# Attention and gated layer on eight cores: a new prologue order, two values as steps, unread products

## The chip, the cores and the metric

One Trainium2 chip, all eight cores, one sequence of 1024 tokens on each core. The metric is the device time of the slowest core in microseconds. No core exchanges data with another.

## The reference, cut to what matters

```python
xn  = layernorm(x) * gamma + beta                  # x: 1024 x 256 a core, float32
q, k, v = xn @ Wq + bq, xn @ Wk + bk, xn @ Wv + bv # 16 heads of 16
q, k = rope(q), rope(k)
p   = softmax(causal(q k^T / sqrt(16)))            # per head, 1024 x 1024
y   = layernorm(x + (x + (p v) @ Wo + bo))         # y1 in the kernel
x_prev = y shifted by one token
r   = sigmoid((mu_r * y + (1 - mu_r) * x_prev) @ Wr.T)
ka  = relu((mu_k * y + (1 - mu_k) * x_prev) @ Wk2.T) ** 2
out = layernorm(y + (y + r * (ka @ Wv2.T)))
```

## The kernel before, in words

**Prologue.** The tokens are handled in two halves of 512 (u = 0, 1), each of four tiles of 128. VectorE computes the statistics of the rows and normalises half 0; ScalarE normalises half 1. TensorE turns the normalised rows with transposes into two banks (`turn`), and ScalarE copies them out with gamma and beta (`turn_out`). TensorE then multiplies with the weights of k and q (`project`). VectorE multiplies the products with the cosine and sine tables and adds them (`products`, `rotate`). Each rotated value is written as a float16 high part (ScalarE, `high`) and a low part, the rest (VectorE for half 0, GpSimd for half 1). The rotary tables of half 1 are first scaled by GpSimd into `late_cos` and `late_sin`, for k and then for q. SP writes the parts to DRAM (`write_part`) and loads them back as stacks of 48 rows, by groups g of four heads (`load_stacks`). The values (`values`, one tile each, two matmuls, each recorded twice because of float32) are projected by TensorE and copied out by ScalarE (`values_out`). `WARM = 56` unread transposes run ahead of the first turn, while x is on its way. All these instructions stand in an order written out by hand, engine by engine.

**Steps.** After that every engine runs through one list, `STEPS`, which a planner (`attention_order`) makes when the kernel is built. There are twelve stages: three ranges of query tiles (0 to 4, 4 to 6, 6 to 8) times four groups of heads. In each stage a first pass computes scores for the row maxima (`max` on TensorE, L1274 and the mask L1282, and the reduction on VectorE, L907). The maxima are split, turned (`mturn`) and loaded into two further rows of the stack (`mload`). A second pass computes the scores again, turned and with the maximum subtracted (`weights`, L1297, and the exponential on ScalarE, L1070), and sums values with them (`pv`, L1364). Diagonal tiles are cut by GpSimd (`cut`). `osum`, `oturn` and `onorm` end a stage. The dense steps of the output projection and the gated layer follow by five groups e of tiles, `FEED`: three of two tiles, two of one (`aturn`, `oproj`, `yturn`, `kproj`, `rproj`, `kv`), and the last two groups have e = 3 and 4.

**The planner** goes through time with estimated durations. At each moment it picks for TensorE the first possible kind in `ORDER[mode]`: T a turn of maxima, 1 or 2 an item of the first or second pass, 11, 22 and 12 two items on the two halves of the array's rows, P a sum, D a dense step. A kind with an exclamation mark is possible only while the backlog of VectorE or ScalarE is below `HUNGRY` (single items: `STARVED`) or, for `D!`, when a dense step has waited for over `PATIENCE`. First-pass items and dense steps share four banks (`S1_BANKS`); second-pass items have three (`S2_BANKS`).

**Unread products.** While only first-pass steps have run (`SECOND_PASS`), `keep_awake` (L1311) adds two matmuls after each item, whose results nobody reads.

## Time and profile before

| | us |
|---|---|
| median of the two timed runs (195.35 and 195.98) | 195.66 |
| the profiled execution | 194.8 |
| span of its slowest core, core 0 | 193.1 |
| spans of the eight cores | 190.4 to 193.1 |
| TensorE, VectorE, ScalarE, GpSimd busy on core 0 | 175.6, 145.2, 119.8, 76.8 |

The span is the time from the first to the last instruction of a core; the profiled execution's own time holds what lies around it as well. Busy time does not say what binds: TensorE counts as busy while pipelined matmuls wait for each other. Two matmul records stand for one float32 matmul with 512 or 256 columns.

### The profile page before, as it was taken

The numbers are of one execution on the slowest core, as the hardware profiler recorded it, in microseconds if no ns is written. First come the engines' busy times: TensorE is split into PE (matmuls) and PEld (weight loads), VectorE is DVE, ScalarE is ACT, GpSimd is POOL, SyncE is SP. The second block draws the span as 40 slices with busy tenths as digits, with TensorE's granted clock in tenths as the row PEclk, the third lists the DMA queues.
The fourth block names the chain that finished last, engine by engine and source line by source line (L and its number), as shares of the span: only waits on it lengthen the run. The fifth ranks groups of instructions, "written<-read, shape, count | busy, mean of one in ns | idle before, by whom it ended". The sixth has DMA issues, their size and how long they took to land.

```text
span 193.1 us, 4869 instructions; the slowest of 8 cores (190.4 to 193.1 us)
## 1 busy us (share of the span) xinstructions
PE 175.6 (91%) x1740; PEld 103.1 (53%) x1740; DVE 145.2 (75%) x315; ACT 119.8 (62%) x256; POOL 76.8 (40%) x157
## 2 busy tenths in 40 slices
PE   6969999988999999999999998999999997878960
PEld 6934564754545444544454464455476544346950
DVE  0544999989999999999998997999970132338563
ACT  3063560340198797799689866999866468853412
POOL 3455680044325665763551305317040066223053
PEclk9987999999999999999999999999999999999997
DMA  4891635785132410000000000000000001100003
GB/s 135 177 331 35 198 101 195 176 228 201 58 104 65 125 45 0 4 4 0 8 1 3 0 4 0 4 0 6 0 5 1 0 2 58 54 3 0 2 0 109
DMA packets 12030, 11.79 MB, mean 61 GB/s; under 512 B 1285, under 2 KB 11494, under 8 KB 12006
## 3 DMA queue, kind: packets, MB, share of 16 engines
q1 hardware_dynamic: 12006, 11.48, 20.4%
q8 instruction: 14, 0.23, 0.5%
q14 instruction: 10, 0.08, 0.1%
HBM read 7.09 MB, written 4.19 MB: 58 GB/s over the span
## 4 chain that ended last, share of the span: by engine, by line
PE 60%; DVE 21%; POOL 5%; issue 4%; DMA 3%; ACT 3%; SPq 1%; POOLq 0%; DVEq 0%; ACTq 0%
DVE mx L907 17%; PE bank L1364 15%; PE bank L1157 12%; PE bank L1274 8%; PE bank L1149 8%; PE bank L1297 6%; DMA w_q<-in_wq 3%; PE bank L1407 3%; PE bank L1373 2%; POOL z L769 2%; PE bank L1282 2%; POOL rdev L652 2%; DVE stats L797 1%; PE bank L1398 1%; PE bank L1385 1%
## 5 line engine op out<-in xcount | busy, mean ns | idle before, releaser
L1070 ACT ACTIVATE probs<-bank 128x512 f32<-128x512 f32 (+2 forms) x160 | 79.4, 555 | 25.3 <-PE bank L1297 24.3
L907 DVE TENSOR_REDUCE mx<-bank 128x1 f32<-128x512 f32 (+3 forms) x160 | 89.8, 629 | 3.2 <-PE bank L1282 1.5
L1274 PE MATMUL bank<-k_stack,q_stack 48*128 48x512 f16 (+3 forms) x192 | 48.6, 328 | 3.0 <-DVE mx L907 0.8
L1364 PE MATMUL bank<-probs,v_padded 128*32 128x256 f32 (+2 forms) x640 | 45.9, 368 | 2.0 <-POOL probs L731 0.8
L1297 PE MATMUL bank<-q_stack,k_stack 50*128 50x256 f16 (+3 forms) x288 | 46.3, 273 | 0.2 <-issue 0.2
L1274 PEld LDWEIGHTS bank<-k_stack,q_stack 48*128 48x128 f16 x192 | 15.7, 93 | 32.1 <-issue 16.4
L731 POOL TENSOR_SCALAR_AFFINE_SELECT probs<-probs 128x512 f32<-128x512 f32 x32 | 20.7, 647 | 27.6 <-ACT probs L1070 27.6
L1282 PE MATMUL bank<-mask 64*128 64x128 f16 (+1 forms) x192 | 22.8, 216 | 0.0
L1364 PEld LDWEIGHTS bank<-probs,v_padded 128*32 128x32 f32 x640 | 14.1, 108 | 14.3 <-issue 11.2
L1297 PEld LDWEIGHTS bank<-q_stack,k_stack 50*128 50x128 f16 x288 | 15.9, 94 | 5.6 <-issue 5.3
L1282 PEld LDWEIGHTS bank<-mask 64*128 64x128 f16 x192 | 15.1, 95 | 2.6
L980 DVE SCALAR_TENSOR_TENSOR z<-r_sb,bank 128x512 f32<-128x512 f32 (+1 forms) x5 | 2.8, 566 | 11.9 <-PE bank L1157 11.9
L769 POOL TENSOR_TENSOR z<-z,y 128x512 f32<-128x512 f32 x3 | 3.8, 1271 | 18.1 <-DVE z L980 18.1
L1149 PE MATMUL bank<-xnT,w_k 128*128 128x512 f32 x16 | 9.0, 716 | 1.9 <-ACT xnT L1002 1.9
L1173 PE MATMUL bank<-ident 128*128 128x128 f32 x56 | 8.7, 332 | 1.6 <-POOL ident L676 1.6
L1093 ACT ACTIVATE mturn<-bank 8x256 f16<-8x256 f16 (+1 forms) x12 | 5.2, 434 | 7.5 <-PE bank L1344 7.5
L1311 PE MATMUL bank<-k_stack,q_stack 48*128 48x512 f16 x52 | 9.6, 375 | 0.0
L652 POOL TENSOR_TENSOR rdev<-vare,exponent 128x2 f32<-128x2 f32 (+2 forms) x12 | 9.0, 750 | 1.0
L1173 PEld LDWEIGHTS bank<-ident 128*128 128x128 f32 x56 | 8.4, 177 | 1.6 <-POOL ident L676 1.6
L1029 ACT ACTIVATE v_padded<-bank 128x256 f32<-128x256 f32 x8 | 3.1, 383 | 9.7 <-PE bank L1157 9.7
L649 POOL TENSOR_SCALAR vare<-mv 128x2 f32<-128x2 f32 (+2 forms) x12 | 2.5, 206 | 16.6 <-DVE mv L802 16.3
L1157 PE MATMUL bank<-w_o,atT 128*128 128x256 f32 x32 | 8.0, 392 | 0.4 <-ACT atT L1111 0.3
(123 smaller groups left out, 248.5 us busy)
## 6 DMA issues: line engine op xcount, KB each, us to landing
k_stack<-k_parts SPq DMA_DIRECT2D x16, 96.0 KB, 2.7
q_stack<-q_parts SPq DMA_DIRECT2D x16, 96.0 KB, 2.9
k_parts<-parts_k SPq DMA_DIRECT2D x4, 256.0 KB, 3.3
q_parts<-parts_q SPq DMA_DIRECT2D x4, 256.0 KB, 2.8
out<-zo SPq DMA_DIRECT2D x3, 256.0 KB, 2.2
x_sb<-in_x SPq DMA_DIRECT2D x2, 256.0 KB, 3.8
x_sb<-in_x SPq DMA_DIRECT2D x1, 512.0 KB, 7.7
cos_sb<-in_cos SPq DMA_DIRECT2D x2, 256.0 KB, 6.9
```

The costliest lines, as they stand in the source:

```text
L652: pool.tensor_tensor(rdev[:, n, 0:tiles], vare[:, n, 0:tiles], exponent[:, 0:tiles], ALU.pow)\
L731: pool.affine_select(out=tile, in_=tile, compare_op=ALU.is_ge, fill=0.0, base=0, pattern=[[0, HG], [1, P]], channel_multiplier=-1).then_in ...
L907: dve.tensor_reduce(mx[:, n % 2, half, at:at + tiles * (number - 1) + 1:tiles], bank[:, 0:number * w].rearrange("p (h w) -> p h w", h=numb ...
L1070: act.activation(probs[:, U % RING, heads[0]:heads[-1] + 1:2, 0:w], banks[S2_BANKS[slot]][:, 0:w * len(heads)] .rearrange("p (h t) -> p h ...
L1149: ins = pe.matmul(bank[:, :], w_sb[n][:, k, c * P:(c + 1) * P], xnT[:, u, k, :], start=(k == 0), stop=(k == KC - 1))
L1157: ins = pe.matmul(bank[:, t * D:(t + 1) * D], src[:, k, t * P:(t + 1) * P], w_sb[w][:, k, :], start=(k == 0), stop=(k == KC - 1))
L1173: pe.transpose(banks[S2_BANKS[2]][:, 0:P], ident[:, :], ident[:, :])
L1274: ins = pe.matmul(banks[S1_BANKS[slot]][:, k * w:(k + 1) * w], q_st[base:base + STACK, pair, t * P:(t + 1) * P], k_st[base:base + STACK, p ...
L1282: ins = pe.matmul(area[:, :, w - P + j * HALF:w], mask[base:base + HALF, 0, j, :], mask[base:base + HALF, 1, j, j * HALF:].unsqueeze(1) .t ...
L1297: ins = pe.matmul(banks[S2_BANKS[slot]][:, k * w:(k + 1) * w], k_st[base:base + STACK + SHIFT, pair, j * P:(j + 1) * P], q_st[base:base + ...
L1311: ins = pe.matmul(banks[bank][:, :], q_st[base:base + STACK, 0, 0:P], k_st[base:base + STACK, 0, 0:CH], start=True, stop=True, skip_group_ ...
L1364: ins = pe.matmul(banks[ACC][VW * h:VW * (h + 1), o + part * w:o + (part + 1) * w], v_pad[:, j, g * HG + h, :], probs[:, U % RING, h, part ...
```

## The change: what it does

- GpSimd makes the late tables of q only once the low parts of q are made.
- The writes of q's parts of half 0, and the first group's loads of q's stack, are issued by ScalarE; SP keeps the rest. The helpers are now `write_part(queue, ...)` and `load_stack(queue, ...)`.
- The two banks of turned rows of half 0 are copied out one by ScalarE, one by VectorE, under separate semaphores.
- The values of tiles 6 and 7 leave the prologue and become the steps `value` (TensorE) and `valueout` (ScalarE) in the first pass's banks; a sum with those tiles waits for them.
- Unread transposes: 20 at the start, 28 once x is loaded, 3 behind the turn, 3 ahead of the first step. Unread products of 512 columns: two ahead of each `oturn` after the last sum, four ahead of `aturn` 3, two ahead of `yturn` 3.
- The planner has new starting times, thresholds and orders.

```diff
@@ -66,18 +66,21 @@
-WARM = 56
-EARLY_BANKS = (S1_BANKS[2], ACC, DENSE, S2_BANKS[2], ACC, DENSE, S2_BANKS[2], DENSE)
+WARM, WARM_LOADED, WARM_TURNED, WARM_STACKS = 20, 28, 3, 3
+EARLY_BANKS = (S1_BANKS[2], ACC, DENSE, S2_BANKS[2], ACC, DENSE)
+VALUES = range(len(EARLY_BANKS), NT)
 EARLY = 3
-HUNGRY, STARVED, PATIENCE = 1.1, 0.27, 4.3
+HUNGRY, STARVED, PATIENCE = 2.23, 0.4, 3.0
 FIRST, LAST = ("split", "klow", "qlow", "mload"), ("x2",)
-ORDER = {"S": ("12!", "T", "22!", "1!", "2!", "11!", "D!", "P", "12", "D"),
-         "P": ("T", "12!", "11!", "P", "22!", "D!", "1!", "12", "D", "2!"),
-         "D": ("22!", "D!", "T", "12!", "11!", "1!", "2!", "P", "D", "12")}
+ORDER = {"S": ("T", "22!", "12!", "11!", "1!", "2!", "12", "D!", "P", "D"),
+         "P": ("T", "12!", "22!", "11!", "2!", "1!", "P", "D!", "12", "D"),
+         "D": ("T", "22!", "1!", "2!", "P", "11!", "12!", "D!", "12", "D")}
@@ -118,14 +121,14 @@
 READ_BY = {"oturn": "onorm", "aturn": "atT", "oproj": "y", "yturn": "y1T", "kproj": "relu", "rproj": "gate",
-           "kv": "ff"}
+           "kv": "ff", "value": "valueout"}
     issue, mode, array = START, "S", [START, START]
-    free = dict.fromkeys(("DVE", "ACT", "POOL", "SP"), START)
+    free = {"DVE": START + 1.0, "ACT": START + 1.0, "POOL": START, "SP": START + 3.0}
     stacks = [[START + 1.0 * g for g in range(NG)], [1e9] * NG]
@@ -159,12 +162,13 @@
     landing = {"mload": 2.4, "write": 2.2, "stack": 2.8}
-    chains = [[START + 30 + 8 * e, [(("x2", e), "POOL", 1.0 * (FEED[e][1] - FEED[e][0]))]] for e in range(NE)]
+    chains = [[START, [(("value", t), "PE", 0.86), (("valueout", t), "ACT", 0.4)]] for t in VALUES]
+    chains += [[START + 30 + 8 * e, [(("x2", e), "POOL", 1.0 * (FEED[e][1] - FEED[e][0]))]] for e in range(NE)]
     chains += [[START + 4.0, [(("klow", 0), "POOL", 1.3), (("klow", 1), "POOL", 1.3), (("write", "k", 1, 1), "SP", 1.0)]],
                [START + 9.0, [(("write", "q", 1, 0), "SP", 1.0)]]]
-    written = set()
+    written, valued = set(), [START] * len(EARLY_BANKS) + [1e9] * len(VALUES)
...
@@ -229,6 +235,7 @@
         sums = (piece < len(PIECES) and cut.get(PIECES[piece][0], 1e9) <= now
+                and valued[UNITS[PIECES[piece][0]][1]] <= now
                 and (PIECES[piece] != (FIRST_UNIT[UNITS[PIECES[piece][0]][0]], 0) or acc_free <= now))
@@ -355,7 +362,10 @@
-SECOND_PASS = min(i for i, s in enumerate(STEPS) if s[0] in ("weights", "pv", *READ_BY))
+LAST_SUM = max(i for i, s in enumerate(STEPS) if s[0] == "pv")
+AWAKE = {"oturn": 2, "aturn": 4, "yturn": 2}
+SECOND_PASS = min(i for i, s in enumerate(STEPS) if s[0] in ("weights", "pv"))
...
@@ -549,6 +560,25 @@
+        def write_part(queue, n, u, part):
+            made = (s_high, s_low)[part][n]
+            kept, which = (q_dram, QPART) if n == "q" else (k_dram, KPART)
+            held = [s for s in range(SLOTS) if which[s] == part]
+            step = held[1] - held[0] if len(held) > 1 else 1
+            for c in range(2):
+                queue.wait_ge(made, 2 * u + c + 1)
+                queue.dma_start(kept[u, held[0]:held[-1] + 1:step, c].rearrange("s p t -> p s t"),
+                                parts[n][:, u, part, c].unsqueeze(1).to_broadcast([P, len(held), CH]))\
+                     .then_inc(s_written[u], 16)
+        def load_stack(queue, n, u, g, odd):
+            stack, kept = (q_st, q_dram) if n == "q" else (k_st, k_dram)
+            pairs = slice(g * GP, (g + 1) * GP)
+            queue.dma_start(stack[odd * HALF:odd * HALF + STACK, pairs, tokens(u)],
+                            kept[u].rearrange("s c (r h o) t -> o (s c r) h t", h=PAIRS, o=2)[odd, :, pairs, :])\
+                 .then_inc(s_stack[u][g], 16)
         with nc.Block() as block:
@@ -561,27 +591,6 @@
                     sp.dma_start(sin_sb[:, tokens(u)], sin[:, tokens(u)]).then_inc(s_table[u], 16)
-                def write_part(n, u, part):
-                    made = (s_high, s_low)[part][n]
-                    kept, which = (q_dram, QPART) if n == "q" else (k_dram, KPART)
-                    held = [s for s in range(SLOTS) if which[s] == part]
-                    step = held[1] - held[0] if len(held) > 1 else 1
-                    for c in range(2):
-                        sp.wait_ge(made, 2 * u + c + 1)
-                        sp.dma_start(kept[u, held[0]:held[-1] + 1:step, c].rearrange("s p t -> p s t"),
-                                     parts[n][:, u, part, c].unsqueeze(1).to_broadcast([P, len(held), CH]))\
-                          .then_inc(s_written[u], 16)
-                def load_stacks(u, g):
-                    pairs = slice(g * GP, (g + 1) * GP)
-                    sp.wait_ge(s_written[u], WRITTEN)
-                    for odd in range(2):
-                        rows_of = slice(odd * HALF, odd * HALF + STACK)
-                        for stack, kept in ((k_st, k_dram), (q_st, q_dram)):
-                            sp.dma_start(stack[rows_of, pairs, tokens(u)],
-                                         kept[u].rearrange("s c (r h o) t -> o (s c r) h t", h=PAIRS, o=2)[odd, :, pairs, :])\
-                              .then_inc(s_stack[u][g], 16)
@@ -602,16 +611,23 @@
                     load_weight(n)
-                for n, part in (("k", 0), ("k", 1), ("q", 0), ("q", 1)):
-                    write_part(n, 0, part)
+                for part in range(2):
+                    write_part(sp, "k", 0, part)
+                sp.wait_ge(s_written[0], WRITTEN)
                 for g in range(NG):
-                    load_stacks(0, g)
+                    for odd in range(2):
+                        for n in "kq" if g else "k":
+                            load_stack(sp, n, 0, g, odd)
                 for step in STEPS:
                     if kind == "write":
-                        write_part(*step[1:])
+                        write_part(sp, *step[1:])
                     elif kind == "stack":
-                        load_stacks(*step[1:])
+                        sp.wait_ge(s_written[1], WRITTEN)
+                        for odd in range(2):
+                            for n in "kq":
+                                load_stack(sp, n, *step[1:], odd)
                     elif kind == "mload":
@@ -710,6 +726,9 @@
                     sigma = scale[:, 0:1] if n == "q" else scale[:, 1:2]
+                    if n == "q":
+                        pool.wait_ge(s_low["q"], 2)
                     for table, dst in ((cos_sb, late_cos[n]), (sin_sb, late_sin[n])):
@@ -860,6 +879,10 @@
                 normalise(NORM0, 0, x_sb[:, 0:CT], xn, CT, s_mv0, s_rdev0, s_xn)
+                dve.wait_ge(s_vectors, 16)
+                dve.wait_ge(s_turned, KC)
+                dve.tensor_scalar(xnT[:, 0, KC - 1, :], banks[(ACC, DENSE)[KC - 1]][:, :], col[:, GAMMA, KC - 1:KC],
+                                  col[:, BETA, KC - 1:KC], ALU.mult, ALU.add).then_inc(s_xnTv, 1)
                 dve.wait_ge(s_x[2], 16)
@@ -996,11 +1019,11 @@
             def _(act):
-                def turn_out(u):
-                    for k in range(KC):
+                def turn_out(u, which):
+                    for k in which:
                         act.wait_ge(s_turned, KC * u + k + 1)
                         act.activation(xnT[:, u, k, :], banks[(ACC, DENSE)[k]][:, :], ACT.Identity,
-                                       bias=col[:, BETA, k:k + 1], scale=col[:, GAMMA, k:k + 1]).then_inc(s_xnT, 1)
+                                       bias=col[:, BETA, k:k + 1], scale=col[:, GAMMA, k:k + 1]).then_inc(s_xnT[u], 1)
@@ -1039,21 +1062,25 @@
                 act.wait_ge(s_vectors, 16)
-                turn_out(0)
+                turn_out(0, range(KC - 1))
                 act.wait_ge(s_turned, KC)
                 high("k", 0)
-                turn_out(1)
+                turn_out(1, range(KC))
                 act.wait_ge(s_bias, 1)
                 high("q", 0)
-                for t in range(2, CT):
-                    values_out(t)
-                for t in range(CT, NT):
+                write_part(act, "q", 0, 0)
+                values_out(2)
+                write_part(act, "q", 0, 1)
+                act.wait_ge(s_written[0], WRITTEN)
+                for odd in range(2):
+                    load_stack(act, "q", 0, 0, odd)
+                for t in range(3, len(EARLY_BANKS)):
                     values_out(t)
@@ -1105,11 +1132,17 @@
                             act.wait_ge(s_written[1], WRITTEN)
-                            act.wait_ge(s_values, NT)
+                            for t in VALUES:
+                                act.wait_ge(*filled(("value", t)))
                         if e in BEFORE:
                            .then_inc(s1_read[S1_SLOT["aturn", e][0]], 1)
+                    elif kind == "valueout":
+                        t = step[1]
+                        act.wait_ge(*filled(("value", t)))
+                        act.activation(v_pad[:, t, :, 0:DH], bank_of(("value", t))[:, 0:D].rearrange("p (h d) -> p h d", h=H),
+                                       ACT.Identity).then_inc(s1_read[S1_SLOT["value", t][0]], 1)
                     elif kind == "y1T":
@@ -1169,10 +1202,19 @@
                 pe.wait_ge(s_ident, 1)
-                for _ in range(WARM):
-                    pe.transpose(banks[S2_BANKS[2]][:, 0:P], ident[:, :], ident[:, :])
+                def unread(number):
+                    for _ in range(number):
+                        pe.transpose(banks[S2_BANKS[2]][:, 0:P], ident[:, :], ident[:, :])
+                unread(WARM)
+                pe.wait_ge(s_x[0], 16)
+                pe.wait_ge(s_x[1], 16)
+                unread(WARM_LOADED)
                 turn(0)
-                pe.wait_ge(s_xnT, KC)
+                unread(WARM_TURNED)
+                pe.wait_ge(s_xnT[0], KC - 1)
+                pe.wait_ge(s_xnTv, 1)
                 pe.wait_ge(s_w["k"], 16)
@@ -1196,7 +1238,7 @@
                 values(0)
-                pe.wait_ge(s_xnT, 2 * KC)
+                pe.wait_ge(s_xnT[1], KC)
                 for t in range(1, 3):
@@ -1206,11 +1248,13 @@
                 pe.wait_ge(s_biasout, 1)
-                for t in range(3, NT):
+                for t in range(3, len(EARLY_BANKS)):
                     values(t)
                 pe.wait_ge(s_mul["k"], 4)
-                pe.wait_ge(s_valuesout, NT)
+                pe.wait_ge(s_valuesout, len(EARLY_BANKS))
+                unread(WARM_STACKS)
@@ -1314,10 +1358,19 @@
-                begun = set()
+                def stay_awake(number):
+                    for _ in range(number):
+                        pe.matmul(banks[S2_BANKS[0]][:, :], ident16[:, :], mask[:, :, :, :].rearrange("p a b n -> p (a b n)"),
+                                  start=True, stop=True, skip_group_check=True)
+                begun, after_sums = set(), False
                     kind = step[0]
+                    if after_sums and kind in AWAKE and (kind == "oturn" or step[1] == EARLY):
+                        stay_awake(AWAKE[kind])
+                    after_sums = after_sums or step == STEPS[LAST_SUM]
                     if kind in ("max", "weights"):
@@ -1355,7 +1408,8 @@
                         if part == 0:
-                            pe.wait_ge(s_valuesout, j + 1)
+                            if j in VALUES:
+                                pe.wait_ge(*read(("value", j)))
                             for slot, made in weights_made(U):
@@ -1365,6 +1419,9 @@
                         ins.then_inc(s_pv, 1)
+                    elif kind == "value":
+                        u, at = divmod(step[1], CT)
+                        rows_times(opened(step), xnT[:, u, :, at * P:(at + 1) * P], "v", 1).then_inc(fill_done(step), 1)
                     elif kind == "oturn":
```

## Rows read from the trace of the kernel before

**Rows 1.** Cores of the run: span, mean granted clock of TensorE

```profile
core 0: 193.1 us, clock 0.985
...
core 1: 190.4 us, clock 0.997
...
core 3: 192.3 us, clock 0.994
...
core 6: 191.9 us, clock 0.994
```

**Rows 2.** VectorE's timeline, first row maxima, cores 0, 1, 3: start, length

```profile
39.44 3.07 DVE L907 TENSOR_REDUCE mx<-bank 128x2 f32<-128x256 f32 x6 [1.00 <-PE bank L1282]
...
36.69 5.79 DVE L907 TENSOR_REDUCE mx<-bank 128x2 f32<-128x256 f32 x11 [1.01 <-PE bank L1282]
...
38.61 3.53 DVE L907 TENSOR_REDUCE mx<-bank 128x2 f32<-128x256 f32 x7 [1.75 <-PE bank L1282]
```

**Rows 3.** TensorE's timeline, turn and first projections, cores 0, 1, 3, 6

```profile
13.06 5.40 PE L1149 MATMUL bank<-xnT,w_k 128*128 128x512 f32 x8 [1.86 <-ACT xnT L1002]
...
12.00 3.70 PE L1149 MATMUL bank<-xnT,w_k 128*128 128x512 f32 x8 [1.49 <-ACT xnT L1002]
...
13.18 3.70 PE L1149 MATMUL bank<-xnT,w_k 128*128 128x512 f32 x8 [1.16 <-ACT xnT L1002]
...
11.43 1.09 PE L1143 MATMUL bank<-ident,xn 128*128 128x128 f32 x8 [1.73 <-DVE xn L811]
...
13.68 3.70 PE L1149 MATMUL bank<-xnT,w_k 128*128 128x512 f32 x8 [1.16 <-ACT xnT L1002]
```

**Rows 4.** Windows: busy of PE, PEld, DVE, ACT, POOL, PEclk, DMA; cores 0, 6

```profile
14.00:15.00 1.00, 1.00 (x3) 0.48 (x2) 0.00 (x0) 0.00 (x0) 0.85 (x3) 0.50 0.27 101
...
14.00:15.00 1.00, 1.00 (x3) 0.38 (x2) 1.00 (x4) 0.00 (x0) 0.85 (x4) 1.00 0.51 187
```

**Rows 5.** Timeline of core 0, rotations on VectorE, a late table on GpSimd

```profile
19.94 0.69 DVE L828 TENSOR_TENSOR rot_k<-mulc,muls 128x512 f32<-128x512 f32 x1
...
25.04 1.49 POOL L714 TENSOR_TENSOR late_sin_q<-sin_sb,scale 128x512 f32<-128x512 f32 x1
...
24.66 0.97 DVE L828 TENSOR_TENSOR rot_q<-mulc,muls 128x512 f32<-128x512 f32 x1
...
25.56 1.52 DVE L829 TENSOR_TENSOR rot_q<-muls,mulc 128x512 f32<-128x512 f32 x1
```

**Rows 6.** Timelines: core 0's turned rows and first products, core 3's late values

```profile
11.58 1.43 ACT L1002 ACTIVATE xnT<-bank,col 128x512 f32<-128x512 f32 x2
...
16.80 0.75 DVE L822 SCALAR_TENSOR_TENSOR mulc<-bank,col,cos_sb 128x512 f32<-128x512 f32 x1 [3.95 <-PE bank L1149]
...
32.40 4.48 PE L1157 MATMUL bank<-w_v,xnT 128*128 128x256 f32 x20
```

**Rows 7.** Core 3: SP's issues, first scores, landing of q_stack's transfers

```profile
27.63 1.99 SPq L572 DMA_DIRECT2D q_parts<-parts_q  x4
...
32.33 0.33 SPq L582 DMA_DIRECT2D k_stack<-k_parts  x1
...
38.14 0.27 PE L1274 MATMUL bank<-k_stack,q_stack 48*128 48x128 f16 x2 [1.26 <-ACT v_padded L1029]
...
DMA to landing us min/median/max: 2.4/3.5/4.1
```

**Rows 8.** Windows of 10 us on core 0, columns as in the windows above

```profile
40.00:50.00 10.00, 9.18 (x115) 5.37 (x111) 9.88 (x20) 1.53 (x3) 4.67 (x7) 1.00 0.58 177
...
130.00:140.00 10.00, 10.00 (x142) 5.17 (x139) 10.00 (x20) 9.10 (x21) 3.83 (x8) 1.00 0.01 3
```

**Rows 9.** Core 0: a window and two rows of TensorE's timeline

```profile
150.00:185.00 35.00, 30.58 (x234) 19.48 (x233) 13.88 (x42) 20.46 (x44) 11.40 (x22) 1.00 0.05 16
...
40.14 0.59 PE L1311 MATMUL bank<-k_stack,q_stack 48*128 48x512 f16 x3
...
171.58 0.80 PE L1385 MATMUL bank<-ident,oattn 128*128 128x128 f32 x4 [0.83 <-DVE oattn L930]
```

5 lines of the change are left out of this document (4 added, 1 removed).

## The prediction

> **What bounds the kernel now.** The view of the cores comes first, since the time is that of the slowest core [rows 1]: core 0 has 193.1 us and the lowest clock, core 1 has 190.4 and the highest. The profiled execution took 194.8 us, so 1.7 us lie outside its span; the median of the two timed runs is 195.66, 0.9 above it. I make the sum against 194.8.
>
> Next, the timeline of VectorE, to find when each core computes its first row maximum, which ends the prologue (load, normalise, project, rotate, write the parts out, load the stacks) [rows 2]. Span minus that start is 193.1 - 39.44 = 153.7 on core 0, 190.4 - 36.69 = 153.7 on core 1 and 192.3 - 38.61 = 153.7 on core 3. The same order of steps runs behind different prologues and takes the same time. So a microsecond won in the prologue of the slowest core is one at the end, and the whole difference between the cores is made in the first 40 us.
>
> Why they differ is in TensorE's timeline and windows. Core 0 runs the first eight records of the projections in 5.40 us, core 1 in 3.70 [rows 3]; core 0's granted clock there is 0.50, which is 1.2 GHz, and core 6's is 1.00, 2.4 GHz [rows 4]. TensorE had stood 1.86 us on core 0 while the turned rows were copied out, but core 6 stood 1.73 before the turn and 1.16 behind it and kept its clock. An idle time makes the drop possible, and does not decide it alone. The other cores lose through late loads of x: core 6 starts these products at 13.68.
>
> Behind the prologue, windows of 10 us show VectorE 9.88 and TensorE 9.18 busy in the first one, and both at 10.00 near 130 us [rows 8]. First the row maxima bind, later TensorE has no room either, and the last part is a chain of dense steps.
>
> **The change part by part.** Core 0 without its clock loss would have a span of 193.1 - 1.7 = 191.4, so cores 3 and 6, at 192.3 and 191.9, are the ones to follow.
>
> *Turned rows by two engines.* ScalarE's two copies take 1.43 us together [rows 6]; TensorE waits 1.16 us for them on core 6 [rows 3]. With one copy on each engine the wait is one copy of 0.7 and a signal. VectorE gets one more instruction of about 0.7 us ahead of its second set of statistics; it later idles 3.95 us for the projection on core 0 [rows 6], and on core 6 it waits for x anyway, so that is hidden. With less cover it would cost its 0.7. Gain between 0 and 0.7; I take 0.4.
>
> *Unread products in TensorE's gaps.* 20 + 28 ahead of the turn and 3 behind it, for 56 ahead. They fill at most 0.3 us behind the turn, and the 28 now begin only when x has landed. On the slowest cores, which kept their clock, they gain nothing; on a core as core 0 they save 5.40 - 3.70 = 1.7. They can lose the same 1.7 where the 28 end early and the gap ahead of the turn grows. I take that no core loses its clock, because core 6 kept it with gaps of 1.73 and 1.16; the other end stays in the range.
>
> *Tables later.* GpSimd now makes q's late tables behind q's low parts, so VectorE rotates q alone. Rotating k with GpSimd quiet took 0.69 an instruction; rotating q beside the late tables took 0.97 and 1.52 [rows 5]. That is 0.28 + 0.83 = 1.1 us. All of it lies on VectorE's path. The tables (1.04 to 1.49 each) come out two or so microseconds before the products that read them, and those read one operand from PSUM. If they came late, the second half of q would wait about 1. Gain 1.1, bounds 0 and 1.5 (if the instructions behind the rotations lose to GpSimd now as the first rotation did). The row fits the Trainium skill, page "SBUF — State Buffer", section "Who interferes with whom": an instruction of VectorE with both inputs in SBUF contends with a GpSimd instruction that reads SBUF. By that rule the moved tables run free beside products with a PSUM input and also disturb nothing there, which keeps the whole gain.
>
> *Two values moved into the order of steps.* Ten matmuls (20 records) of late values take 4.48 us, 0.87 a tile with its tail [rows 6], so TensorE is ready 2 x 0.87 = 1.7 earlier. The copies of the last values go too; three unread transposes (0.3, as eight took 1.09 [rows 3]) come in. ScalarE's high parts of the second half follow the last value, so they and the writes of half 1 move up by as much. In the steps, two products of 0.87 and two copies come in. The planner can take them from the start, after a patience of 3.0, in the stretch where TensorE still has 0.8 us of idle and works off unread products too [rows 8]. Cost 0 there, 1.7 if they fall where TensorE is full, nothing below zero, as no wait is taken away; I take 0.
>
> *Queries' DMAs on ScalarE's queue.* On core 3 SP ends its last write of q at 29.62 and starts the stack loads at 32.33, 2.7 later; four issues then make up the first group, 0.5 each as the four writes took 1.99, and TensorE opens the scores at 38.14, 1.26 late [rows 7]; landing has a median of 3.5 and a maximum of 4.1. With two queues the first group costs two issues a queue, 1.0 less. Against it: ScalarE's program now writes q high, copies value 2, writes q low and then stands until all parts have landed; behind it are the copies of values 3 to 5, which TensorE needs only at the end. That is some 0.5 of added delay for the last write. There is a rule against this part: the Trainium skill, page "DMA: Bandwidth & Descriptors", section "Issuing engines are not separate DMA queues", says that a second issuing engine saves only the time of issuing. The trace leaves just that 1.0 to save. By the rule the part gives 0.5 net. Bounds from the landings: up to 1.6 if they came at the shortest 2.4 in place of 3.5, and a loss of 0.6 at the longest 4.1 beside no saving; I take 0.5.
>
> *The sum* for core 3. TensorE: the late values ended near 36.9; minus 0.4, minus 1.7, plus 0.8 for the last copy and its signals (0.5) and the transposes (0.3) gives 35.6 [rows 6]. VectorE's rotation minus 0.4 and 1.1 is ahead of that. Stacks: 38.1 minus 0.4, minus 0.9 (q's low parts wait for ScalarE's high parts, which move a little less than VectorE's rotations do), minus 0.5 net is 36.3. Core 6's products start at 13.68 and core 3's at 13.18 [rows 3], 0.5 apart, so its TensorE gives 36.1. What ends last is therefore the stack loads on one core and TensorE on another, both at 36.1 to 36.3, and the first maximum follows 0.5 behind (38.61 behind 38.14), at 36.7. Span 36.7 + 153.7 = 190.4, with 1.7 outside 192.1.
>
> *Unread products near the end.* Two ahead of the last turn of sums, four ahead of the turn for e = 3, two ahead of the next. Three such products took 0.59 us, so 0.2 to 0.3 each; four fit the 0.83 that TensorE waits ahead of its turn [rows 9]. The clock there is 1.00 already, so nothing is gained; cost 0 to 0.9, I take 0.1. That gives 192.2.
>
> *The order of steps.* Mixed pairs now go ahead of sums and dense steps, both backlogs may reach 2.23, and overdue dense steps rank lower. The trace has no row for this. Bounds: TensorE idled 35.0 - 30.6 = 4.4 of the 35 us up to 185 [rows 9], of which I let 3 be winnable; and one group's dense work pushed behind the last exponentials costs about 5 (worked out below). I take 0, nearest to the full windows of [rows 8].
>
> **The rivals.** *The order packs the end better.* For it: TensorE still waits 0.8 ahead of dense steps near the end [rows 9]. Against: it is full for most of the time. 2 to 3 us less, 189.6.
>
> *The prologue gives half.* The clock falls on a late core (up to 1.7 back), or the last write of q waits on ScalarE behind a copy and stacks land at the 4.1 of the slowest row. The slowest core with either stands 1.3 to 1.7 higher: 193.7. For it: one of eight cores dropped before, and the gap ahead of the turn may grow.
>
> *Not what it says.* Order costs what the prologue wins: two values at 0.87 each in a full stretch and unread products 0.9, 2.6 in all of 2.7 won. About 194.8.
>
> *Slower.* The order postpones dense work. If the k, r and v products of one two-tile group (three times two tiles, each at the 0.87 of a tile of values) go behind the last exponentials, where neither ScalarE nor VectorE has other work, 5.2 us come back on top of 192.2: 197.4, above the profiled 194.8 and the median of 195.66; a second such group gives 202.6. It decides as soon as more than 2.7 us of TensorE's work moves there without filling an idle time.
>
> **How the numbers follow.** Forecast 192.2, from 191.1 to 193.2, chance 0.46. Better end 189.6: 0.22. Half a prologue 193.7: 0.19. Not what it says 194.8: 0.06. Slower 197.4: 0.07. Leaving out about 0.1 at each end, the range is 189.3 to 195.3. Two per cent, about what a measurement tells from no change here, is 191.75 below and 199.6 above: the first rival (0.22) and a good third of the forecast's own range (0.18) are faster by over 2%, 0.40; 0.03 of the slow rival lies beyond the upper bound; 0.57 between.
>
> **What would show it.** Right: the first maximum on the slowest core near 36.7, both rotations of q at 0.69, clock 1.00 from 13 to 17 us on all cores, values 6 and 7 before 50 us, and span minus first maximum at 153.7 again. If that difference is not 153.7, the order of steps did it, in either direction. A stack landing last on every core would make ScalarE's queue the step that failed; a clock of 0.50 near 13 us on a late core, the unread products.

## The result and the profile after

| | before | after |
|---|---|---|
| median over the runs, us | 195.51 (20 runs) | 197.14 (21 runs) |
| the profiled execution, us | 194.8 | 197.67 |
| median span over cores and runs (before: its runs beside the experiments) | 192.1 | 193.8 |
| median of the slowest span of a run (before: the same) | 193.3 | 195.3 |

The ratio is 1.0075, interval 1.0052 to 1.0097: about 0.75% slower, less than 2% but outside the uncertainty. Left out of the ratio are the runs with a disturbed die (211 to 214 us, in both kernels) and four more of the changed kernel, of 198.5 to 199.7 us, in each of which one or two cores took 196.7 to 198.0. The forecast was 192.2 with a range up to 195.3, so the range misses too.

The view of the cores of the changed kernel, against [rows 1]:

```profile
core 0: 195.1 us, clock 0.988
core 1: 195.4 us, clock 0.988
core 2: 193.9 us, clock 0.995
core 3: 193.9 us, clock 0.994
core 4: 193.8 us, clock 0.991
core 5: 195.9 us, clock 0.987
core 6: 195.0 us, clock 0.980
core 7: 193.1 us, clock 0.989
```

All eight are longer than most were before, also cores 2 and 3, whose clock is as high as any. Two things are to be separated, as in the prediction: when a core computes its first row maximum, and what follows. The timeline of VectorE of the changed kernel (start, length, tile), first row maxima of cores 0, 1, 3 and 5, against [rows 2]:

```profile
38.06 2.11 DVE L930 TENSOR_REDUCE mx<-bank 128x2 f32<-128x256 f32 x4
...
38.50 2.11 DVE L930 TENSOR_REDUCE mx<-bank 128x2 f32<-128x256 f32 x4 [0.31 <-PE bank L1326]
...
36.40 2.11 DVE L930 TENSOR_REDUCE mx<-bank 128x2 f32<-128x256 f32 x4
...
37.41 0.76 DVE L930 TENSOR_REDUCE mx<-bank 128x2 f32<-128x256 f32 x2 [1.22 <-PE bank L1326]
```

Span minus this start is 195.1 - 38.06 = 157.0 on core 0, 195.4 - 38.50 = 156.9 on core 1, 193.9 - 36.40 = 157.5 on core 3 and 195.9 - 37.41 = 158.5 on core 5. It was 153.7 on each core of [rows 2]. The prediction said that if this constant changed, the order of steps did it. It changed by 3.1 to 3.3 us on five of the eight cores, by 3.8 and 4.1 on cores 3 and 2, and by 4.8 on core 5; the 3.2 of core 1 is followed below.

The starts themselves fall in two sets. TensorE's timeline of the changed kernel, the first eight projection records of cores 0, 1, 3 and 6, against [rows 3]:

```profile
12.78 5.37 PE L1182 MATMUL bank<-xnT,w_k 128*128 128x512 f32 x8 [0.70 <-ACT xnT L1025]
...
13.01 5.40 PE L1182 MATMUL bank<-xnT,w_k 128*128 128x512 f32 x8 [2.28 <-ACT xnT L1025]
...
12.96 3.67 PE L1182 MATMUL bank<-xnT,w_k 128*128 128x512 f32 x8 [0.69 <-ACT xnT L1025]
...
13.01 5.40 PE L1182 MATMUL bank<-xnT,w_k 128*128 128x512 f32 x8 [2.05 <-ACT xnT L1025]
```

Three cores of eight ran these at 1.2 GHz, where one did before. The profiles of e1 to e4, e8, e10 and e11 below have the same unread transposes and the same copies up to here, and in them it is four cores of 56, none or one in each, so three is a high count for this placing. On the cores that kept 2.4 GHz and whose stacks were in time, the first maximum stands 36.40 - 12.96 = 23.44 behind the projections' start; before it was 24.69 at the least [rows 2, 3]. Those cores reach it between 36.13 and 36.99, around the 36.7 forecast for the slowest.

Core 5 kept its clock through the projections and lost it later. Its TensorE timeline and windows (busy of PE, PEld, DVE, ACT, POOL; PEclk; DMA share; GB/s) in the changed kernel:

```profile
36.92 0.29 PE L1318 MATMUL bank<-k_stack,q_stack 48*128 48x128 f16 x4 [1.16 <-DMA q_stack<-q_parts]
...
38.00:39.00 1.00, 1.00 (x12) 0.68 (x10) 0.23 (x2) 0.00 (x0) 0.31 (x1) 0.50 1.09 220
```

TensorE waited 1.16 us for q's stack, and its clock was 0.50 at 38 us, while its DMA engines were busy all the time.

Then what follows the first maximum. VectorE's and TensorE's timelines of core 3 in the changed kernel, the last rotation, the first maxima and the two values:

```profile
35.73 0.69 DVE L848 TENSOR_TENSOR rot_q<-muls,mulc 128x512 f32<-128x512 f32 x1
36.40 2.11 DVE L930 TENSOR_REDUCE mx<-bank 128x2 f32<-128x256 f32 x4
39.93 14.62 DVE L930 TENSOR_REDUCE mx<-bank 128x1 f32<-128x384 f32 x28 [1.42 <-PE bank L1326]
...
37.54 1.99 PE L1190 MATMUL bank<-w_v,xnT 128*128 128x256 f32 x8
```

VectorE has four reductions, then stands 1.42 us while TensorE makes both values. It is the engine that binds there [rows 8].

Part 5 of the page (group, count, busy, mean ns, idle time just before and its releaser), the row maxima, in the changed kernel:

```profile
L930 DVE TENSOR_REDUCE mx<-bank 128x1 f32<-128x512 f32 (+3 forms) x160 | 90.5, 630 | 10.4 <-PE bank L1326 5.1
```

The same 160 reductions at the same 0.63 us, with 10.4 us of idle time before them. The kernel before has 3.2 there, and e3 below, which keeps its list of steps, 3.9.

### The profile page after: what moved, and what is told of

The parts are those of the page before. It is cut to its first block, busy times and chain, and to the rows that moved or that the text cites. A ratio compares the mean times of both kernels' runs of the same rounds, so it can differ in the third digit from the quotient of the medians.

```text
span 195.9 us, 4857 instructions; the slowest of 8 cores (193.1 to 195.9 us)
## 1 busy us (share of the span) xinstructions
PE 179.6 (92%) x1746; PEld 102.4 (52%) x1746; DVE 145.9 (74%) x316; ACT 119.0 (61%) x255; POOL 75.5 (39%) x157
## 4 chain that ended last, share of the span: by engine, by line
PE 61%; DVE 13%; DMA 8%; POOL 6%; ACT 4%; issue 4%; SPq 1%; POOLq 0%; ACTq 0%; DVEq 0%
PE bank L1418 17%; PE bank L1190 11%; PE bank L1318 11%; DVE mx L930 8%; PE bank L1341 8%; DMA w_q<-in_wq 3%; PE bank L1464 3%; DMA q_stack<-q_parts 3%; PE bank L1326 3%; PE bank L1430 2%; POOL rdev L668 2%; DMA q_parts<-parts_q 2%; DVE stats L816 2%; DVE y L964 1%; PE bank L1355 1%
## 5 line engine op out<-in xcount | busy, mean ns | idle before, releaser
L930 DVE TENSOR_REDUCE mx<-bank 128x1 f32<-128x512 f32 (+3 forms) x160 | 90.5, 630 | 10.4 <-PE bank L1326 5.1
L1318 PE MATMUL bank<-k_stack,q_stack 48*128 48x512 f16 (+3 forms) x192 | 46.5, 331 | 3.0 <-DVE mx L930 1.6
L1341 PE MATMUL bank<-q_stack,k_stack 50*128 50x256 f16 (+3 forms) x288 | 45.0, 273 | 0.6 <-ACT probs L1097 0.4
L750 POOL TENSOR_SCALAR_AFFINE_SELECT probs<-probs 128x512 f32<-128x512 f32 x32 | 20.2, 637 | 33.4 <-ACT probs L1097 31.9
L1318 PEld LDWEIGHTS bank<-k_stack,q_stack 48*128 48x128 f16 x192 | 14.6, 94 | 31.0 <-issue 16.0
L1341 PEld LDWEIGHTS bank<-q_stack,k_stack 50*128 50x128 f16 x288 | 15.1, 94 | 9.2 <-issue 7.9
L1003 DVE SCALAR_TENSOR_TENSOR z<-r_sb,bank 128x512 f32<-128x512 f32 (+1 forms) x5 | 2.9, 573 | 10.4 <-PE bank L1190 10.4
L1355 PE MATMUL bank<-k_stack,q_stack 48*128 48x512 f16 x52 | 10.2, 410 | 0.0
L1182 PE MATMUL bank<-xnT,w_k 128*128 128x512 f32 x16 | 7.3, 599 | 1.4 <-ACT xnT L1025 1.4
L1190 PE MATMUL bank<-w_v,xnT 128*128 128x256 f32 x32 | 8.1, 403 | 0.0
```

The costliest lines, as they stand in the source:

```text
L750: pool.affine_select(out=tile, in_=tile, compare_op=ALU.is_ge, fill=0.0, base=0, pattern=[[0, HG], [1, P]], channel_multiplier=-1).then_in ...
L930: dve.tensor_reduce(mx[:, n % 2, half, at:at + tiles * (number - 1) + 1:tiles], bank[:, 0:number * w].rearrange("p (h w) -> p h w", h=numb ...
L1182: ins = pe.matmul(bank[:, :], w_sb[n][:, k, c * P:(c + 1) * P], xnT[:, u, k, :], start=(k == 0), stop=(k == KC - 1))
L1190: ins = pe.matmul(bank[:, t * D:(t + 1) * D], src[:, k, t * P:(t + 1) * P], w_sb[w][:, k, :], start=(k == 0), stop=(k == KC - 1))
L1318: ins = pe.matmul(banks[S1_BANKS[slot]][:, k * w:(k + 1) * w], q_st[base:base + STACK, pair, t * P:(t + 1) * P], k_st[base:base + STACK, p ...
L1341: ins = pe.matmul(banks[S2_BANKS[slot]][:, k * w:(k + 1) * w], k_st[base:base + STACK + SHIFT, pair, j * P:(j + 1) * P], q_st[base:base + ...
```

## The experiments

e1 to e4 were measured together, then e5 to e8, then e9 to e12, each group with the kernel before in it, against which its ratios stand. A difference of some tenths of a per cent between two groups is weaker than one inside a group. "Distance" is span minus first row maximum. "Last sum" is the copy of the last `osum` (ScalarE) minus the first maximum: 130.2 before, 133.1 after.

**e1, the old order with the values as steps.** The changed kernel with the old lists and thresholds.

```diff
-HUNGRY, STARVED, PATIENCE = 2.23, 0.4, 3.0
+HUNGRY, STARVED, PATIENCE = 1.1, 0.27, 4.3
...
-    free = {"DVE": START + 1.0, "ACT": START + 1.0, "POOL": START, "SP": START + 3.0}
+    free = dict.fromkeys(("DVE", "ACT", "POOL", "SP"), START)
```
(`ORDER` as before too.)

> The changed kernel with the planner's orders, thresholds and starting times of the kernel before; the two values stay steps. In the changed kernel the last copy of sums comes 133.1 us behind the first row maximum, against 130.2 before. Theory A (two causes: the values hold TensorE while VectorE has no maxima left, 1.5 us; the new order costs the other 1.4): this kernel stands at 131.5 to 132 and gains about 1 us. Theory B (all of it is the order): 130.2 and 3 us gained. Theory C (all of it is the values, wherever they stand): 133, nothing gained.

Measured: 208.74 us, ratio 1.0685 (1.0634 to 1.0736), distance 205.7 - 36.10 = 169.6 on core 0. Neither number was near. With the old lists the planner puts the two values elsewhere and every later choice shifts; the estimate that the planner itself makes of the end rises from 154.7 to 165.8 us behind its start. A window of core 0 (columns as above) shows TensorE with a gap of 1 us in 5 and a lower clock (0.69), where TensorE of the kernel before was full from 130 to 140 us [rows 8]:

```profile
136.00:141.00 5.00, 4.03 (x37) 1.59 (x39) 3.81 (x7) 3.94 (x9) 0.84 (x2) 0.69 0.00 0
```

So the two edits don't add up in this planner, and the order can't be judged with the values as planned steps.

The planner's estimate was there for every list before anything ran, and it ranks them all rightly: 154.7 us for the list of before, 156.3 for that of e2, 157.1 for that of the changed kernel and 165.8 for this one. Measured from the first row maximum to the end, in the median of the eight cores, they took 153.7, 156.0, 157.0 and 169.

**e2, the new order with all eight values in the prologue.**

```diff
-EARLY_BANKS = (S1_BANKS[2], ACC, DENSE, S2_BANKS[2], ACC, DENSE)
+EARLY_BANKS = (S1_BANKS[2], ACC, DENSE, S2_BANKS[2], ACC, DENSE, S2_BANKS[2], DENSE)
```

> The changed kernel with all eight values in the prologue again, new orders and thresholds kept. First row maximum 1.7 us later than with the change on a core of the same kind, since TensorE has two more tiles of 0.87 us. From there to the last copy of sums: theory A 131.5 (only the order's cost left), so the time stays within 0.5 us of the changed kernel; theory B 133 and 1.5 us slower; theory C 130.2 and 1.3 us faster.

Measured: 196.70 us, ratio 1.0073 (1.0045 to 1.0102); core 3's distance is 195.4 - 39.11 = 156.3. The last sum is at 131.6: half of the 2.9 us went with the values, half stayed with the order. The time hardly moved against the changed kernel (ratio 1.0073 for 1.0075), since the values stand in the prologue again: on cores at full clock the first maximum is 25.2 to 25.5 us behind the projections, in place of 23.4 to 23.8.

**e3, the changed prologue alone.** e2 with the old lists and thresholds of e1 and `AWAKE = {}`; `STEPS` is then item by item that of before.

> The changed prologue alone: values in the prologue, orders, thresholds and starting times of before (the list of steps is then that of before), no unread products near the end. From the first row maximum to the last copy of sums 130.2 as before by every theory. First row maximum on cores that keep their clock 1 to 1.5 us earlier than before. Time: 193.5 to 194.5 if the clock falls as seldom as before, 195 and more if the prologue's unread products let it fall on more cores (three of eight in the changed kernel's profile against one before).

Measured: 194.49 us, ratio 0.9968 (0.9935 to 1.0000), distances 153.4 to 154.0, last sum at 130.1. The constant is back, which clears everything of the prologue from the blame for the 3.2 us. In time e3 is 2.2 us below e2, which differs from it by the new list and the unread products near the end alone: the list costs more in time than the 1.5 us at the last sum (131.6 for 130.1).

The first maximum was expected 1 to 1.5 us earlier than before, and this missed: it stands 25.16 to 25.48 behind the projections, against 24.69 to 25.54 before on the cores at full clock. VectorE's timeline of core 3 in e3:

```profile
37.84 4.59 DVE L930 TENSOR_REDUCE mx<-bank 128x2 f32<-128x256 f32 x9 [1.73 <-PE bank L1326]
```

VectorE has finished its rotations and waits 1.73 us for TensorE, which still makes values 6 and 7: the first maximum stands 37.84 - 12.67 = 25.17 behind the projections. The other parts of the prologue had to be tried where that wait is gone (e8).

The last copies of sums (ScalarE's timeline) on core 3 in the changed kernel, in e2 and in e3 set the three apart:

```profile
169.49 0.36 ACT L1128 ACTIVATE osum<-bank 128x256 f32<-128x256 f32 x1
```
```profile
170.68 0.36 ACT L1128 ACTIVATE osum<-bank 128x256 f32<-128x256 f32 x1
```
```profile
167.90 0.38 ACT L1128 ACTIVATE osum<-bank 128x256 f32<-128x256 f32 x1
```

Minus the first maxima at 36.40, 39.11 and 37.84 these are 133.1, 131.6 and 130.1. And the last row maxima of the list on core 3 (VectorE's timeline), of the changed kernel and of e3, show how the order differs:

```profile
139.66 6.26 DVE L930 TENSOR_REDUCE mx<-bank 128x1 f32<-128x384 f32 x11
```
```profile
134.03 4.86 DVE L930 TENSOR_REDUCE mx<-bank 128x1 f32<-128x512 f32 x8
```

With the old list VectorE is through with its maxima 134.03 + 4.86 - 37.84 = 101.1 us behind the start of the first; in the changed kernel it needs 139.66 + 6.26 - 36.40 = 109.5, and in e2 108.0. What hangs on the last maxima comes later.

**e4, the changed kernel without the unread products near the end.**

```diff
-AWAKE = {"oturn": 2, "aturn": 4, "yturn": 2}
+AWAKE = {}
```

> The changed kernel without the unread products around the last dense steps. From the last copy of sums to the end the changed kernel takes 0.3 us longer than the kernel before. If those products are the reason, this kernel is 0.3 us (0.2 to 0.5) faster and its clock near the end stays at 1.00; if they keep the clock up there, it is slower by 0.5 or more.

Measured: 197.21 us, ratio 1.0102 (1.0059 to 1.0146); the median span over cores is 194.3 against 193.8 of the changed kernel. Windows of core 3, first without, then with the unread products:

```profile
171.00:174.00 3.00, 2.64 (x8) 2.00 (x9) 0.94 (x3) 0.77 (x2) 1.03 (x1) 0.50 0.02 5
174.00:177.00 3.00, 3.00 (x9) 2.37 (x8) 1.74 (x5) 0.00 (x0) 0.75 (x2) 0.50 0.00 0
```
```profile
171.00:174.00 3.00, 2.76 (x14) 1.81 (x13) 1.54 (x5) 0.66 (x2) 1.04 (x1) 1.00 0.03 5
174.00:177.00 3.00, 2.80 (x13) 1.93 (x12) 2.86 (x9) 0.59 (x1) 1.63 (x4) 1.00 0.00 0
```

With this list, the unread products hold the clock on that core. They are not the loss. In the runs that enter the ratios, the granted clock of a core is below 0.98 on 22 of 48 cores without them and on none of 128 with them. They don't hold it everywhere: in e12, which has them too, three of eight cores fell there (core 4 to 0.57 from 168 to 171 us). In e3, with the old list and without them, all eight cores have 1.00 from 168 to 186.

**e5 and e6, how many unread transposes, and where.** e3 with the old 56 at the start and none behind x or the turn (e5), and with 20, 40 behind x and 8 behind the turn (e6). Where none stand behind x (e5, e9, e12), TensorE's two waits for x ahead of them are gone as well.

```diff
-WARM, WARM_LOADED, WARM_TURNED, WARM_STACKS = 20, 28, 3, 3
+WARM, WARM_LOADED, WARM_TURNED, WARM_STACKS = 56, 0, 0, 3      # e5
+WARM, WARM_LOADED, WARM_TURNED, WARM_STACKS = 20, 40, 8, 3     # e6
```

> Changed prologue alone (values in the prologue, old list of steps), and also the old unread transposes: 56 at the start, none behind the landing of x or behind the turn. If the new placing of these products lets the clock fall on more cores, fewer cores take 5.4 us for the first eight projection records here and the time is 0.5 to 1 us below that of the changed prologue alone (194.5). If the new placing helps as it was forecast to, this kernel is up to 1 us slower. If neither, the same within 0.3%.

> Changed prologue alone with the gaps filled: 20 transposes at the start, 40 in place of 28 once x has landed, 8 in place of 3 behind the turn. If idle time around the turn is what lets the clock fall, no core takes 5.4 us for the first eight projection records (all 3.7), and the slowest core comes out 0.5 to 1 us earlier. If the clock falls all the same, the cause is another. The cost is at most 0.3 us where the transposes reach into the turn.

Measured: e5 194.16 us, ratio 0.9965 (0.9946 to 0.9983); e6 194.53, ratio 0.9974 (0.9952 to 0.9996). Neither profile has a core at 5.4 us in the first projections. The three placings can't be told from each other by these times, so no gain of the new placing is shown. The first projections of core 0 in e5 (TensorE's timeline), where nothing stands between them and the turn:

```profile
12.41 3.67 PE L1182 MATMUL bank<-xnT,w_k 128*128 128x512 f32 x8 [1.02 <-ACT xnT L1025]
```

The wait with two copying engines is 1.02 us, against 1.16 with one before [rows 3]. The 0.69 of the changed kernel is shorter only because three unread transposes stand in the wait.

**e7, one engine for the turned rows.** e3 with both banks copied by ScalarE.

```diff
-                turn_out(0, range(KC - 1))
+                turn_out(0, range(KC))
...
-                pe.wait_ge(s_xnTv, 1)
```

> Changed prologue alone, with both banks of turned rows of half 0 copied out by ScalarE as before. By the forecast's step this is 0.4 us slower (wait behind the turn 1.16 in place of 0.7) on cores whose ScalarE was free in time. If on the late cores ScalarE is held by the squares of the weights (wait of 2 us in either kernel), the loss on those is the one copy, 0.7.

Measured: 195.41 us, ratio 1.0010 (0.9983 to 1.0037), next to 0.9965 and 0.9974 of e5 and e6. The first projections of cores 0 and 3 in e7 (TensorE's timeline) and core 0's first maximum (VectorE's):

```profile
13.16 5.13 PE L1179 MATMUL bank<-xnT,w_k 128*128 128x512 f32 x8 [0.97 <-ACT xnT L1022]
...
12.24 5.40 PE L1179 MATMUL bank<-xnT,w_k 128*128 128x512 f32 x8 [1.60 <-ACT xnT L1022]
...
39.78 10.85 DVE L927 TENSOR_REDUCE mx<-bank 128x2 f32<-128x256 f32 x21 [2.13 <-PE bank L1322]
```

Three of eight cores ran these eight records at 5.13 to 5.40 us, at the low clock. The second engine is worth 0.9 to 1.2 us in time against e6 and e5, and about 0.8 (0.4% of 195) against e3. The wait explains 0.14 of it; the three cores at the low clock have 193.2 to 193.5 us in this profile and the other five 190.2 to 192.3. That the second engine keeps the clock up is not shown by one profile.

**e8, the values as steps where VectorE has work in hand.** e3 with values 6 and 7 put into the old list by hand, one behind eight items of the first pass and one behind twelve, in place of the unread products there.

```diff
 STEPS, PARTNER = attention_order()
+for _t, _after in ((6, ("max", 0, 7)), (7, ("max", 0, 11))):
+    _i = STEPS.index(_after) + 1
+    STEPS[_i:_i] = [("value", _t), ("valueout", _t)]
+QUIET = [("max", 0, 6), ("max", 0, 7), ("max", 0, 10), ("max", 0, 11)]   # no unread products behind these
```

> Changed prologue and the old list of steps, with the two values put into it by hand, apart from each other, behind the eighth and the twelfth item of the first stage, in place of unread products there. If the values cost 1.5 us only because they came together while VectorE had two pairs of maxima in hand, the distance from the first maximum to the last copy of sums is 130.2 to 130.5 and the time 1.2 to 1.7 us below the changed prologue alone. If they cost what they take on TensorE wherever they stand, it is 131.5 and the gain nothing.

Measured: 194.60 us, ratio 0.9982 (0.9951 to 1.0013). Timelines of core 3 in e8, VectorE, a value on TensorE, the last sum:

```profile
35.74 3.99 DVE L932 TENSOR_REDUCE mx<-bank 128x2 f32<-128x256 f32 x8
39.97 15.84 DVE L932 TENSOR_REDUCE mx<-bank 128x1 f32<-128x512 f32 x30 [0.23 <-PE bank L1328]
...
38.39 1.13 PE L1192 MATMUL bank<-w_v,xnT 128*128 128x256 f32 x4
...
166.27 0.38 ACT L1130 ACTIVATE osum<-bank 128x256 f32<-128x256 f32 x1
```

In place of 1.42 us, VectorE waits 0.23. The first maximum is 23.4 to 23.8 behind the projections, as in the changed kernel, and the last sum at 166.27 - 35.74 = 130.5, against 133.1: the values as steps cost 0.4 at the last sum here, 1.5 in the changed kernel. Two things differ between those, not one: the values stand apart and later, and the unread products behind four items are gone (three such products take 0.59 us [rows 9]). How much of the 1.1 comes from the place alone was not tried. The median span over cores fell to 190.4 (e3: 191.5). But the slowest core of a run has a median of 192.8 (e3: 192.6), and in its profile core 4 ran the first projections in 5.40 us. The typical core won 1.1 us and the time did not.

The granted clock of a core was below 0.98 on 13 of 80 cores in the runs of e8 that enter its ratio, with spans of 192.5 to 193.9, and on none of 96 in e3, which has the same unread transposes. At which time these cores lost their clock is not on record.

**e9, e8 with other unread transposes.** 56 at the start, none behind x, 8 behind the turn.

```diff
-WARM, WARM_LOADED, WARM_TURNED, WARM_STACKS = 20, 28, 3, 3
+WARM, WARM_LOADED, WARM_TURNED, WARM_STACKS = 56, 0, 8, 3
```

> The kernel with the values put in by hand, and unread transposes 56 at the start and 8 behind the turn (none behind the landing of x). The core median should stay at the 190.4 of the kernel with values by hand. If its slow cores (slowest core 192.8 in the median of its runs) come from the clock falling around the turn, the slowest core is now near 191.4 and the time 193.0 to 193.4, 1% under the kernel before. If they come from late stacks, it stays at 194.5.

Measured: 193.34 us, ratio 0.9925 (0.9905 to 0.9945), below both kernels and outside the interval, though less than 2% under the one before. The first projections of cores 0, 1 and 2 in e9 (TensorE's timeline):

```profile
12.49 3.68 PE L1184 MATMUL bank<-xnT,w_k 128*128 128x512 f32 x8
...
11.39 3.67 PE L1184 MATMUL bank<-xnT,w_k 128*128 128x512 f32 x8
...
11.99 3.70 PE L1184 MATMUL bank<-xnT,w_k 128*128 128x512 f32 x8 [0.56 <-ACT xnT L1027]
```

All eight cores have 3.67 to 3.70; the slowest core of a run has a median of 191.6 at nearly the same median core (190.5), and none of 48 cores has a clock below 0.98. That the unread transposes did this is not shown: e11 below, measured together with e9 and with the transposes of e8, has 193.41 us and one core of 40 below 0.98.

**e10, the late tables early.** e8 with q's late tables made right behind k's.

```diff
-                    if n == "q":
-
-                        pool.wait_ge(s_low["q"], 2)
```

> The kernel with the values put in by hand, but q's late tables made right behind k's. The forecast's step says that VectorE's rotations of q then take 0.97 and 1.52 in place of 0.69 each, and that the first maximum comes 1.1 us later. The rival: VectorE has slack before the first maximum (in the changed prologue alone it waits 1.7 us for TensorE there); with two values less on TensorE that slack is gone or nearly, so 0 to 1.1 is lost; 0.5 us or more slower speaks for the step.

Measured: 195.52 us, ratio 1.0030 (1.0010 to 1.0050), 0.5% or 0.9 us above e8, which was measured in another group. VectorE's and GpSimd's timelines of core 3 in e10, then of core 3 in e8:

```profile
22.63 0.97 DVE L846 TENSOR_TENSOR rot_q<-mulc,muls 128x512 f32<-128x512 f32 x1
23.00 1.49 POOL L732 TENSOR_TENSOR late_sin_q<-sin_sb,scale 128x512 f32<-128x512 f32 x1
23.52 1.52 DVE L847 TENSOR_TENSOR rot_q<-muls,mulc 128x512 f32<-128x512 f32 x1
...
35.52 0.69 DVE L846 TENSOR_TENSOR rot_q<-mulc,muls 128x512 f32<-128x512 f32 x1
35.71 3.07 POOL L689 TENSOR_TENSOR parts_k<-rot_k,parts_k 128x512 f16<-128x512 f32 x2 [9.49 <-ACT parts_k L1047]
36.12 1.65 DVE L847 TENSOR_TENSOR rot_q<-muls,mulc 128x512 f32<-128x512 f32 x1
37.69 0.41 DVE L929 TENSOR_REDUCE mx<-bank 128x2 f32<-128x256 f32 x1
```
```profile
35.05 0.69 DVE L850 TENSOR_TENSOR rot_q<-muls,mulc 128x512 f32<-128x512 f32 x1
35.26 2.61 POOL L689 TENSOR_TENSOR parts_k<-rot_k,parts_k 128x512 f16<-128x512 f32 x2 [5.68 <-ACT parts_k L1050]
```

The rotations of half 0 take 0.97 and 1.52 us beside the late tables again, as in [rows 5]. The last rotation of half 1 takes 1.65, where it takes 0.69 in e8; by then the tables are long made, and what runs beside it is GpSimd's low part of k. In e8 the rotation begins 0.2 us ahead of that instruction, here 0.4 behind it. The first maximum stands 37.69 - 12.75 = 24.94 behind the projections, 1.5 later than in e8. On two cores of like start (core 1 here, core 6 in e8) the low part of k starts at 35.80 and 35.83, the last rotation at 36.21 and 35.62. So the tables bring the last rotation 0.6 us later, and because it then meets GpSimd, it takes 0.96 longer.

**e11, all of q's DMAs on SP.** e8 with the writes and the first loads of q's stack back on SP.

```diff
-                write_part(act, "q", 0, 0)
                 values_out(2)
-                write_part(act, "q", 0, 1)
-                act.wait_ge(s_written[0], WRITTEN)
-                for odd in range(2):
-                    load_stack(act, "q", 0, 0, odd)
```

> The kernel with the values put in by hand, with all writes and stack loads issued by SP again. The forecast's step gives the second queue 0.5 us where stacks land last. If so, more cores wait for the stacks ahead of the first scores, and the time is 0.3 to 0.8 us longer. If the transfers' own length rules (5 us from issue to landing on the slowest core of the changed kernel) and not the issuing, the time is the same within 0.3%.

Measured: 193.41 us, ratio 0.9930 (0.9903 to 0.9957), below the 0.9982 of e8. The first maximum is 23.4 to 23.8 behind the projections on seven cores of the profile, as in e8 on six, and the median core has 190.3 against 190.4. So on a typical core the queue makes no difference. The difference in the slowest core (191.7 against 192.8) comes with fewer cores of low clock (1 of 40 below 0.98, against 13 of 80). Not every low clock of a core is lost around the turn: cores 1 and 3 of e11 have 1.00 there and lose it from 156 to 160 us (0.70 and 0.76). e8 and e11 were measured in different groups, and I don't take the 0.5% as shown to be the queue's.

**e12, the changed kernel with e9's unread transposes.**

```diff
-WARM, WARM_LOADED, WARM_TURNED, WARM_STACKS = 20, 28, 3, 3
+WARM, WARM_LOADED, WARM_TURNED, WARM_STACKS = 56, 0, 8, 3
```

> The changed kernel as it is (new orders, values as steps, unread products near the end) with unread transposes 56 at the start and 8 behind the turn. If the clock falling around the turn on more cores is a part of why the change is slower, this one is 0.7 to 1.5 us faster than the changed kernel (197.1), with no core at 5.4 us for the first eight projection records. If only values and order matter, it stays within 0.4 us.

Measured: 196.41 us, ratio 1.0073 (1.0048 to 1.0097), the ratio of the changed kernel again; the gain that I expected from the clock didn't show. All eight cores run the first projections at 3.67 to 3.70 us and the first maxima stand at 35.24 to 36.86, yet the distances are 157.0 to 158.4; the three of 158.3 and 158.4 are the cores whose clock fell from 168 to 174. The slowest core of a run has a median of 194.7, against 195.3. So the clock explains some 0.5 us at most; the list of steps explains the rest.

## Why the prediction missed, step by step

- **Order of steps taken at 0: wrong, by 1.5 us at the last sum and 2.2 in time.** This was the step without a row, and its value was chosen from full windows of the old list, which say nothing of a new one. e2 against e3 measures it. The planner's own estimate would have been a row: 154.7 us for the old list and 157.1 for the new, with the last item of the first pass at 100.8 and 108.8, where the traces have the last maxima through at 101.1 and 109.5. The prediction also read the change of `ORDER` only in part: it says that mixed pairs go ahead of sums and dense steps, but in mode S the old order had `12!` first, and the new one puts `22!`, two items of the second pass, ahead of it. The rival *slower* (197.4, chance 0.07) gave about the measured 197.14, but by luck and not by its mechanism: 16 dense steps stand behind the last item of the second pass in either list. Counted with the values left out, 17 turns of sums and dense steps precede the last item of the first pass in the new list, 14 in the old. Dense work moved forward. What differs is the mixing: an item of the first pass is followed directly by one of the second 110 times in place of 129, and TensorE's steps change between scores, sums and dense work 183 times in place of 171. VectorE's maxima end 6.9 us later with that list (e2 against e3). That this mixing is the cause is argued, not tried; e1's list has nearly the same counts (108 and 181) and is 12 us worse, so the counts alone don't set the time.
- **Two values at cost 0: wrong, by 1.5 us.** The prediction's rule, that a change of the 153.7 is the order's doing, failed here: half of it came from these two steps. The gain in the prologue is real (25.17 to 23.44 behind the projections, 1.73 for the 1.7 taken). But I priced the steps by TensorE's idle time in a window of 10 us, while the planner put both behind the first four items, where VectorE had four reductions in hand. The upper bound, 1.7, was nearly the value. e8 shows 0.4 for the same work at another place, with fewer unread products beside it.
- **No core loses its clock: wrong.** Three of eight did in the profile, and core 5 at 37 to 41 us. The test I named (clock 1.00 from 13 to 17 us on all cores) failed. I took core 6 of [rows 3], which kept its clock with gaps of 1.73 and 1.16, as the pattern; here core 0 lost it with a gap of 0.70. In the profile this is most of the 38.50 - 36.7 = 1.8 us by which core 1 missed; in the median time, by e12, it is 0.5 or less.
- **Turned rows by two engines, 0.4: right in sign, mis-sized.** The wait fell by 0.14, from 1.16 to the 1.02 of e5, and not to one copy of 0.7 and a signal. ScalarE began its first copy before the turn had ended (at 11.69 on core 3 of the kernel before, where the turn ended at 12.02), so one of the two copies was partly hidden already, and VectorE's copy takes 0.81. The 0.8 of e7 is mostly something else, perhaps the clock.
- **Tables later, 1.1: near in number, in part by another path.** Both rotations at 0.69, as named. The forecast assumed TensorE's 1.7 was won as well; under that condition e10 gives 0.9 in time and 1.5 at the first maximum. Of the 1.1 that the two rotations lose, only 0.6 arrives at the last rotation, so not all of it lies on VectorE's path; the other 0.9 of the 1.5 is the last rotation's meeting with GpSimd's low part of k, which the prediction doesn't have. In e3 the gain is hidden behind TensorE. By the Trainium skill, page "SBUF — State Buffer", section "Who interferes with whom", a VectorE instruction with both inputs in SBUF contends with a GpSimd instruction that reads SBUF. Both meetings agree with it: 0.97 and 1.52 us beside the tables, 1.65 behind the start of the low part of k, 0.69 alone.
- **ScalarE's queue, 0.5 net: not there.** e11 gives the same first maximum without it. The Trainium skill, page "DMA: Bandwidth & Descriptors", section "Issuing engines are not separate DMA queues", allows only the time of issuing; here even that did not reach the end, because on seven of eight cores, with either queue, TensorE didn't wait for the stacks. Where a stack was last, it was q's, in either kernel: 0.55 on core 0 of e8, 0.68 on core 3 of e11, 1.16 on core 5 of the changed kernel.
- **Unread products near the end, cost 0.1, no gain: wrong for this list.** The prediction took the clock of 1.00 there from the old list. From the last sum to the end it took 24.4 us on core 3, against 23.5 of e3, but without them the clock falls and the median core is 0.5 us longer (e4: 194.3, changed kernel: 193.8). The time hardly shows it (197.21 and 197.14).

The sum: core 1 ended at 38.50 + 156.9 = 195.4, the forecast was 36.7 + 153.7 = 190.4; 1.8 of the 5.0 is the prologue of the slowest cores, 3.2 the steps (1.5 order, 1.5 values, the rest near the end). Core 5 divides otherwise, 0.7 and 4.8, and the 4.8 hold its fall of the clock at 38 us. Against the kernel before, the better prologue was outweighed by the 3.2; with the old list it leaves 0.6 us (e3), and with the values spread as well up to 1.6 (e9).

Open are: what in the new list costs its 1.5 us, why one core falls and another does not with the same gap, and what made the slow cores of e8 rarer in e9 and e11.

## What to carry to other kernels

When a change touches both a prologue and a planned list, don't carry the constant "end minus first step" over to the new list: it belongs to the list. Where a planner makes the list, read the end that it estimates for the old and for the new one first; here it was 2.4 us longer for the new. The price of a step inserted on one engine is read at its very place, from how much work the next engine has in hand there, not from the idle share of a wide window; the same two products cost 1.5 us together behind four items, and 0.4 apart behind eight and twelve and in place of unread products. On a run of eight cores the time is that of the slowest, so an edit that helps the typical core by 1 us can give nothing (e8) as long as some core of most runs is at a low clock.
